# Values and the second half of the queries moved from ahead of the attention into it

## What was changed

The class row's and the tiles' keys and the queries 0 to 3 are computed first, with two of the four value items; the other two value items and queries 4 to 7 become fill of attention units 0 to 2, where all four score steps of a unit now stand at its start and the exponentials are placed by a table. The low parts of panels 5 to 8 move from VectorE (one instruction of 128x2048) to GpSimd (four of 128x512), where those of 9 on already were; VectorE keeps panels 2 to 4. TensorE waits for the key panel's low part by itself. From panel 4 on the two first buffers of the ring change places, so that panel 4 takes the keys' buffer and panel 5 the values'.

```diff
@@ -743,10 +744,11 @@
 
 UNIT = [(0, 0), (1, 0), (2, 0), (0, 1), (1, 1), (2, 1), (3, 0), (3, 1)]
 UNITS = len(UNIT)
+FIRST_UNITS = 3
 
 KEY_PARTS = (slice(0, 2), slice(2, 4))
 CLS = NB
-VECTOR_SPLITS = range(F_PANEL - 1)
+VECTOR_SPLITS = range(Q_PANEL + 3)
 
 STATS = {"ns": "n", "ms": "m"}
 ITEMS = ("x", "cv", "cvt", "ck", "ckt", "v", "k", "q", "o", "oc", "y", "f", "fc")
@@ -765,43 +767,50 @@
 
     x = lambda tile: [("x", tile, 0), ("x", tile, 1)]
     y = lambda tile: [("y", tile, 0), ("y", tile, 1)]
-    s = [("ns", 2), ("n", 2), ("ns", 3), ("cv",), ("n", 3)] + x(2) + [("kp", 0)] + x(3) + [("kp", 1)]
-    s += [("split", 2), ("v", 0), ("cvt",), ("v", 1), ("low", 2), ("ck",)]
-    s += [("v", 2), ("ckt",), ("v", 3), ("split", 3), ("low", 3), ("k", 0)]
-    s += [("split", 4), ("k", 1)]
-    s += [("low", 4), ("split", 5)]
-    s += [("q", 0), ("low", 5), ("q", 1), ("split", 6), ("q", 2), ("low", 6), ("q", 3)]
-    s += [("split", 7), ("q", 4), ("sums", 6), ("low", 7)]
-
     o = lambda b, half, *panels: [("o", p, b, half) for p in panels]
+    s = [("ns", 2), ("n", 2), ("ns", 3), ("ck",), ("kp", 0), ("n", 3)] + x(2) + [("kp", 1)] + x(3) + [("split", 2)]
+    s += [("cv",), ("ckt",), ("cvt",), ("low", 2), ("k", 0), ("split", 3), ("k", 1), ("q", 0), ("low", 3), ("q", 1)]
+    s += [("split", 4), ("q", 2), ("low", 4), ("q", 3), ("v", 0), ("v", 1)]
+
     fill = {
-        (0, 1): [("q", 5)], (0, 2): [("sums", 7)], (0, 3): [("split", 8)],
-        (1, 1): [("q", 6), ("low", 8)], (1, 2): [("sums", 8)], (1, 3): [("oc", 0)],
-        (2, 0): [("q", 7)], (2, 1): [("oc", 1)], (2, 2): [("split", 9)], (2, 3): [("low", 9), ("oc", 2)],
-        (3, 0): o(0, 0, 0), (3, 1): o(0, 0, 1) + [("sums", 9)], (3, 2): o(0, 0, 2), (3, 3): o(0, 0, 3) + o(1, 0, 0),
-        (4, 0): [("oc", 3)], (4, 1): o(1, 0, 1), (4, 2): o(1, 0, 2) + [("ms", CLS)], (4, 3): o(1, 0, 3) + o(2, 0, 0) + [("m", CLS)],
-        (5, 0): y(CLS)[:1], (5, 1): o(2, 0, 1), (5, 2): y(CLS)[1:] + o(2, 0, 2), (5, 3): o(2, 0, 3) + o(0, 1, 0),
-        (6, 1): o(0, 1, 1), (6, 2): o(0, 1, 2), (6, 3): o(0, 1, 3) + [("ms", 0)] + o(1, 1, 0),
-        (7, 0): [("m", 0)], (7, 1): o(1, 1, 1), (7, 2): o(1, 1, 2) + y(0)[:1], (7, 3): o(1, 1, 3) + [("ms", 1)] + o(2, 1, 0),
-        (8, 0): y(0)[1:] + [("m", 1)], (8, 1): o(2, 1, 1) + [("split", 10), ("low", 10)] + y(1)[:1],
+        (0, 0): [("v", 2), ("sums", 6)], (0, 1): [("v", 3), ("split", 5)], (0, 2): [("low", 5), ("q", 4)],
+        (1, 0): [("split", 6)], (1, 1): [("low", 6), ("q", 5)], (1, 2): [("split", 7), ("sums", 7), ("q", 6)], (1, 3): [("low", 7)],
+        (2, 1): [("q", 7)], (2, 2): [("split", 8), ("oc", 0), ("sums", 8)], (2, 3): [("oc", 1)],
+        (3, 0): o(0, 0, 0) + [("low", 8)], (3, 1): o(0, 0, 1), (3, 2): [("split", 9), ("oc", 2)],
+        (3, 3): o(0, 0, 2) + [("low", 9), ("sums", 9)],
+        (4, 0): o(0, 0, 3), (4, 1): o(1, 0, 0, 1), (4, 2): [("oc", 3)] + o(1, 0, 2) + [("ms", CLS)], (4, 3): o(1, 0, 3) + [("m", CLS)],
+        (5, 0): y(CLS)[:1] + o(2, 0, 0), (5, 1): o(2, 0, 1), (5, 2): y(CLS)[1:] + o(2, 0, 2), (5, 3): o(2, 0, 3),
+        (6, 0): o(0, 1, 0), (6, 1): o(0, 1, 1), (6, 2): o(0, 1, 2), (6, 3): o(0, 1, 3) + [("ms", 0)],
+        (7, 0): o(1, 1, 0) + [("m", 0)], (7, 1): o(1, 1, 1), (7, 2): o(1, 1, 2) + y(0)[:1], (7, 3): o(1, 1, 3) + [("ms", 1)],
+        (8, 0): y(0)[1:] + o(2, 1, 0) + [("m", 1)], (8, 1): o(2, 1, 1) + [("split", 10), ("low", 10)] + y(1)[:1],
         (8, 2): o(2, 1, 2) + y(1)[1:], (8, 3): o(2, 1, 3) + [("ms", 2)] + o(3, 0, 0),
+    }
+    first_exponentials = {
+        (0, 0): (0,), (0, 1): (1,), (0, 2): (2,), (0, 3): (3,), (1, 0): (), (1, 1): (0, 1), (1, 2): (2, 3), (1, 3): (),
+        (2, 0): (), (2, 1): (0, 1), (2, 2): (2,), (2, 3): (3,), (3, 0): (),
     }
     for u in range(UNITS + 1):
         for j in range(4):
             quarter = 4 * u + j - 1
             exponentials = [("ex", quarter // 4, quarter % 4)] if 0 <= quarter < 4 * UNITS else []
+            if u < FIRST_UNITS or (u == FIRST_UNITS and j == 0):
+                exponentials = [("ex", u, k) for k in first_exponentials[u, j]]
             turns = [("t", u - 1, j)] if u >= 1 else []
             late = 1 if u == 2 else 0
-            if u < UNITS:
-                s += {0: [("sc", u, 0), ("sc", u, 1)], 1: [], 2: [("sc", u, 3)], 3: []}[j]
-            s += exponentials + turns if j == 0 else turns + exponentials
+            if u < FIRST_UNITS:
+                s += [("sc", u, k) for k in range(4)] if j == 0 else []
+                s += turns + (exponentials if j < 3 else [])
+            else:
+                if u < UNITS:
+                    s += {0: [("sc", u, 0), ("sc", u, 1)], 1: [], 2: [("sc", u, 3)], 3: []}[j]
+                s += exponentials + turns if j == 0 else turns + (exponentials if j < 3 else [])
             if u >= 2 and j == 0:
                 s += [("pv", u - 2)]
             if u >= 2 and j == 1:
                 s += [("am", u - 2)]
             if u >= 1 and j == 1:
                 s += [("on", u - 1), ("rb", u - 1)]
-            if u < UNITS and j == 1:
+            if FIRST_UNITS <= u < UNITS and j == 1:
                 s += [("sc", u, 2)]
             if u >= 2 and j == 1 + late:
                 s += [("al", u - 2)]
@@ -809,6 +818,8 @@
                 s += [("tl", u - 2)]
             if u >= 1 and j == 3:
                 s += [("a", u - 1), ("ac", u - 1)]
+            if j == 3:
+                s += exponentials
             s += fill.get((u, j), [])
     last = UNITS - 1
     s += [("pv", last), ("m", 2)] + o(3, 0, 1) + [("am", last), ("al", last)] + o(3, 0, 2) + [("tl", last)]
@@ -822,7 +833,7 @@
 
 def banks_of(seq):
 
-    attention = range(seq.index(("q", 4)), len(seq) - [step[0] for step in seq][::-1].index("pv"))
+    attention = range(seq.index(("v", 0)), len(seq) - [step[0] for step in seq][::-1].index("pv"))
     bank, before, latest, turn = {}, {}, {}, 0
     for i, step in enumerate(seq):
         if step[0] in ITEMS:
@@ -838,7 +849,10 @@
 
 def place_of(panel):
 
-    return panel % RING if panel < F_PANEL else RING if panel == F_PANEL else (panel - 1) % RING
+    if panel < RING or panel == F_PANEL:
+        return min(panel, RING)
+    place = panel % RING if panel < F_PANEL else (panel - 1) % RING
+    return {0: 1, 1: 0}.get(place, place)
 
 
 def panel_of(step):
@@ -1314,7 +1328,10 @@
                     pe.wait_ge(item_taken, ITEM[BEFORE[step]] + 1)
                 panel = panel_of(step)
                 if panel is not None:
-                    pe.wait_ge(split_low, panel + 1)
+                    if panel == K_PANEL:
+                        pe.wait_ge(mem["key_panel_low"], 1)
+                    else:
+                        pe.wait_ge(split_low, panel + 1)
                     W = (wh[place_of(panel)], wl[place_of(panel)])
                 if kind in ("x", "y"):
                     _, tile, half = step
@@ -1327,7 +1344,7 @@
                                                    xn[NORMS[norm] % 2][0:rows, c:c + P], ident[0:rows, 0:rows])
                 elif kind in ("cv", "ck"):
 
-                    if kind == "cv":
+                    if kind == "ck":
                         pe.wait_ge(mem["early_low"], 2)
                         pe.wait_ge(mem["tokens_evicted"], STEPS)
                     last = three(bank[:, 0:KVW], lambda k, i: C[k][:, i, 0:1].broadcast_to([P, P]), lambda k, i: W[k][:, i, :])
@@ -1369,7 +1386,7 @@
                 if kind in ITEMS:
                     item(step)
                 elif kind == "kp":
-                    pe.wait_ge(split_low, K_PANEL + 1)
+                    pe.wait_ge(mem["key_panel_low"], 1)
                     pe.wait_ge(mem["early_low"], 6)
                     key_part(step[1], KEY_PARTS[0])
                 elif kind == "sc":
```

More of the change, by code:

```diff
@@ L258, in prelude @@
         low_ready = sem("p_low_ready")
-        p1_low = sem("p_second_panel_low")
-        mem["tokens_multiplied"], mem["tokens_evicted"], mem["early_low"], mem["rows_turned"] = multiplied, evicted, low_ready, turned
+        key_low = sem("p_key_panel_low")
+        mem["tokens_multiplied"], mem["tokens_evicted"], mem["early_low"], mem["rows_turned"], mem["key_panel_low"] = (
+            multiplied, evicted, low_ready, turned, key_low)
         def tile_parts(t, half):
@@ L417, in _ @@
             pool.wait_ge(mem["split_high"], 2)
-            pool.wait_ge(p1_low, 1)
+            pool.wait_ge(key_low, 1)
             G_.tensor_tensor(mem["w0"][:, 1].rearrange("p i n -> p (i n)"), mem["stage"][0][:],
@@ L666, in _ @@
                                     mem["w1"][:, 0].rearrange("p i n -> p (i n)").bitcast(F32),
-                                    ALU.subtract).then_inc(p1_low, 1)
+                                    ALU.subtract).then_inc(key_low, 1)
                 if i == LOW_AFTER:
```

## What the kernel has to compute

```python
h = tok(log_dt, Lambda, W, 1024)                       # (32, 128, 1024)
h = concat([cls, h], axis=1)
n = layernorm(h)
q, k, v = n @ wq.T, n @ wk.T, n @ wv.T                 # 32 heads of 32; 8 key heads, each for 4 query heads
q, k = q*cos + rotate_half(q)*sin, k*cos + rotate_half(k)*sin
attn = softmax(causal(q @ k.T / sqrt(32)))
h = h + (attn @ v) @ wo.T
h = h + layernorm(h) @ W_q.T                           # W_q = sum(alphas * bases)
```

## Baseline

| | before |
|---|---|
| median of three runs | 340.91 us (339.5 to 341.61) |
| the profiled execution | 341.11 us |
| its span, slowest core | 339.3 us |
| TensorE busy | 270.7 us, 80% |
| VectorE busy | 213.3 us, 63% |
| ScalarE busy | 164.2 us, 48% |
| GpSimd busy | 156.6 us, 46% |
| granted TensorE clock, slowest core | 0.925 |

### One profiled run, no edit

How to read it: one execution, slowest core, us unless ns; L and a number is a source line. 1 busy time by engine, 2 the same in 40 slices (tenths; PEclk the granted TensorE clock), 3 DMA queues, 4 the chain that set the end, 5 groups by cost and what they waited for, 6 DMA issues and landing times.

```text
span 339.3 us, 7669 instructions; the slowest of 8 cores (332.9 to 339.3 us)
## 1 busy us (share of the span) xinstructions
PE 270.7 (80%) x3084; PEld 242.0 (71%) x3084; DVE 213.3 (63%) x371; ACT 164.2 (48%) x446; POOL 156.6 (46%) x129
## 2 busy tenths in 40 slices
PE   0026667648599999998367979998889899999996
PEld 0026567647499998886245748788778689999996
DVE  1999988999752466639515479697788575531111
ACT  2986727356715022233265398789679726030000
POOL 3496799899700028377903557200000252950000
PEclk9998779787879999999559979999999999999999
DMA  6906989754591297300330210300000030411111
GB/s 198 360 20 249 352 258 306 211 173 112 124 261 50 98 228 297 124 0 2 125 124 0 81 44 3 125 2 2 0 3 3 0 120 6 156 47 35 48 46 48
DMA packets 17203, 37.66 MB, mean 111 GB/s; under 512 B 9840, under 2 KB 12432, under 8 KB 13840
## 3 DMA queue, kind: packets, MB, share of 16 engines
q1 hardware_dynamic: 15872, 28.76, 27.7%
q0 software_dynamic: 1152, 8.39, 7.0%
q10 hardware_dynamic: 144, 0.02, 0.0%
HBM read 24.57 MB, written 8.40 MB: 97 GB/s over the span
## 4 chain that ended last, share of the span: by engine, by line
PE 60%; POOL 14%; DVE 9%; issue 7%; ACT 6%; DMA 3%; DVEq 0%; POOLq 0%; ACTq 0%; SPq 0%
PE pI L1295 30%; PE pS L1295 16%; POOL work L413 4%; POOL work L414 4%; PE pT L1397 3%; PE pO L1414 2%; PE pS L1386 2%; DMA logdt<-in_log_dt 2%; DMA stage<-in_panels 2%; PE pW L696 2%; ACT pr L1123 1%; POOL rs L1075 1%; PE pW L716 1%; POOL wsum L1053 1%; POOL phase L391 1%
## 5 line engine op out<-in xcount | busy, mean ns | idle before, releaser
L1123 ACT ACTIVATE pr<-pr,top 128x128 f32<-128x128 f32 x128 | 49.6, 395 | 7.0 <-DVE top L1241 7.0
L696 PE MATMUL pW<-pick,base 128*128 128x32 bf16 x768 | 21.2, 185 | 29.7 <-POOL pick L367 23.0
L1075 POOL TENSOR_TENSOR rs<-rs,rope 128x512 f32<-128x512 f32 x10 | 20.7, 2068 | 48.6 <-DVE KT L1193 25.4
L696 PEld LDWEIGHTS pW<-pick,base 128*128 128x128 bf16 x768 | 20.6, 102 | 30.0 <-POOL pick L367 23.0
L1295 PE MATMUL pI<-w,th 128*128 128x256 f32 x176 | 33.6, 290 | 1.3 <-DVE x L1280 1.0
L1280 DVE TENSOR_TENSOR x<-pI,x 128x256 f32<-128x256 f32 x37 | 15.6, 420 | 30.4 <-PE pI L1295 30.3
L716 PE MATMUL pW<-work 128*64 128x64 f32 x512 | 22.4, 249 | 14.7 <-POOL work L413 4.4
L716 PEld LDWEIGHTS pW<-work 128*64 128x64 f32 x512 | 20.2, 162 | 16.7 <-issue 9.9
L1397 PE MATMUL pT<-ident,pr 128*128 128x128 f32 x128 | 20.9, 287 | 12.3 <-ACT pt L1135 11.9
L1135 ACT ACTIVATE pt<-pT 128x512 f32<-128x512 f32 x32 | 18.8, 589 | 24.2 <-PE pT L1397 17.4
L1295 PEld LDWEIGHTS pI<-w,th 128*128 128x128 f32 x176 | 27.2, 191 | 2.2 <-DVE x L1280 1.7
(11 more groups left out here) (237 smaller groups left out, 817.9 us busy)
## 6 DMA issues: line engine op xcount, KB each, us to landing
stage<-in_panels SPq DMA_DIRECT2D x10, 1024.0 KB, 7.1
base<-in_bases POOLq DMA_DIRECT2D x8, 1024.0 KB, 7.4
wf<-wfs SPq DMA_DIRECT2D x4, 1024.0 KB, 8.4
stage<-wf SPq DMA_DIRECT2D x4, 1024.0 KB, 4.9
x<-x_tok SPq DMA_DIRECT2D x4, 512.0 KB, 12.0
out_tokens<-x SPq DMA_DIRECT2D x16, 128.0 KB, 1.9
x_tok<-xk SPq DMA_DIRECT2D x10, 128.0 KB, 3.6
wfs<-x_tok SPq DMA_DIRECT2D x2, 512.0 KB, 4.5
```

Of the source, the lines that this page charges most:

```text
L696: last = nc.tensor.matmul(pW[n % 2 if n < LATE else 1][:, i, OB * b:OB * (b + 1)], base[n % NBASE][:, b, P * i:P * (i + 1)], pick[:, NPART ...
L1075: nc.gpsimd.tensor_tensor(both(rs[r % 2][:]), both(rs[r % 2][:]), sin, ALU.mult).then_inc(sin_done, 1)
L1123: last = nc.scalar.activation(v, v, ACT.Exp, scale=-1.0, bias=top[par][:, 4 * j + m:4 * j + m + 1], accum_out=sums[par][:, 4 * j + m:4 * j ...
```

## A guess before measuring

TensorE was taken to bound the kernel wherever its inputs are ready. Moving work behind the first scores wins 16 us at best; the engines' waits take back about 5 us, leaving 11 us: 330 us, between 321 and 339.

## Measured

Change in run time: -4.5%.

The kernel takes 325.37 us (median of four runs, 325.01 to 325.97) where the one before takes 340.90 us beside it: a ratio of 0.9551, 95% interval 0.9517 to 0.9585. That is 15.5 us, within the range and 4.6 us beyond the point forecast. Some executions run longer, with a few cores at a lower clock, and the ratios leave them out: two of four with panel 8's copy moved alone and one of five with the low parts back on VectorE.

A forecast was written before the change was run, and what follows sets the result against it.

The forecast's parts named there:

- the range: Whole kernel: predicted time between 321 and 339 us.
- the point forecast: Whole kernel: predicted time of 330 us, from a gain of 11 us.
- TensorE idled 14.0 us and lost clock: First to fourth unit's scores: 14.0 us idle and at least 2.4 us of slow clock can be won.
- ready work was missing: First to fourth unit's scores: TensorE lacks ready work, working only 35.22 of 49.20 us.
- the late panel load in the chain: Chain between first and fourth unit's scores: a 5.73 us panel load, issuable only after earlier low parts and sums.
- First scores near 142 us, the fourth unit's at 184 us: Attention's start: first scores 11.2 us earlier, near 142 us; fourth unit's scores at 184 us instead of 202.2.
- the best case: Up to the fourth unit's scores: 16 us won, with the class item paid later.
- the engines' waits on each other: Stretch filled by the change: waits take back about a third, 5 us, leaving 11 us.
- its term for the slow clock: First to fourth unit's scores: 2.4 us less TensorE work, a query item taking 7.81 us against 5.44 at full clock.
- the class item's 1.85 us: First to fourth unit's scores: one class item of 1.85 us moves behind them and is paid later.
- The other side: GpSimd's queue holds up the last queries: fourth unit's scores no earlier than 206 us, kernel 345 us; slower 0.08.

## Review

### Why the prediction held, and the step that was mis-sized

The main cause of the 15.5 us is the work that was moved. Two value items and a query item stood ahead of attention, where TensorE was full; now they run behind the first scores, where it used to idle 14.0 of the 49.2 us up to the fourth unit's scores (the stretch, below). With these three items alone put back in front, and every other part of the change kept, the kernel took 335.27 us, 0.9825 of the time before instead of 0.9551: 9.3 us of the gain. About 4 us more, between 1.9 and 6.0 by the interval, were one blocked step: in the kernel before, ScalarE's high copy of panel 8 waited 6.20 us for its load with exponentials and an eviction behind it, and moving this copy alone in the old kernel gave 0.9884 (0.9823 to 0.9945). What is left of the 15.5 us, some 2 us, lies within the intervals.

Point by point:

- **That TensorE idled 14.0 us and lost clock between the first and the fourth unit's scores, and that this could be won.** It was: the idle time there fell to 3.3 us and the mean clock went from 0.80 to 1.00. The prediction gave as reason that ready work was missing, and named the late panel load in the chain. Both were real, and the work is the larger: with the blocked copy gone but the items still in front, 9.0 us of idle time and a clock of 0.87 remained.
- **First scores near 142 us, the fourth unit's at 184 us.** Measured 140.1 and 183.2 us. Counting items at their length in the trace (5.76 us for two value items, 5.44 us for a query item) was enough. The extra 1.6 us of the front are no more than executions differ by: in three traces of kernels that are the same up to the first scores, these came at 138.1, 138.8 and 139.9 us on the mean of the eight cores.
- **That 16 us is the best case, and that the engines' waits on each other take back a third of it, 5 us.** The best case is the step that was mis-sized, in its term for the slow clock. That term was 2.4 us, the excess of one query item, which put TensorE's work in the stretch at 42 us. It measured 39.86 us: of the 35.2 us of before, with 11.2 us moved in and 1.85 us moved out, 35.2 + 11.2 - 1.85 - 39.86 = 4.7 us of slow clock came back on the slowest core. Even the class item's 1.85 us was a length at a low clock; one takes 0.98 us in the kernel after. The waits came out near the 5 us: TensorE idled 3.3 us in the stretch (1.6 us for ScalarE, 1.3 us for a rotary product), and between the fourth and the eighth unit's scores 1.8 us more than before (51.30 - 47.11 against 49.20 - 46.85 us). That is in part luck, as they were not where the prediction had them. GpSimd was expected at 27.08 + 3 x 5.0 = 42 us of work in the stretch and had 32.92 of 43.2 us: some 5 us of its sums fell ahead of the first scores or behind the fourth, and two rotary products took 1.3 us each instead of 3.2, as no low part on VectorE held them any more. And the longest wait, 2.35 us behind the fourth scores, was for the low part of panel 9, which GpSimd makes in both kernels; behind it the clock fell, another 1.8 us that the sum did not have.
- **The other side: GpSimd's one queue holds up the last queries.** The fourth unit's scores waited 1.3 us for it, and came at 183.2 us. With the low parts of four panels back on VectorE the ratio was 0.9549 and these scores came within 0.6 us of where they were. The low part costs more on GpSimd, 4.57 us in one piece (128x2048, in the prelude) against 2.27 us on VectorE, but GpSimd, busy for 32.92 of 43.2 us, had the time. The Trainium skill, "GPSIMD Engine Reference", section "Elementwise — side-by-side cycle accounting", gives 4497 and 2293 ns for a two-input addition of 2048 columns; the trace agrees.

Two behaviours of the chip were at work. ScalarE kept its order: an eviction whose input was ready at 165.6 us started at 172.25 us, behind a copy that waited for a DMA and the exponentials after it. The Trainium skill, "Perfetto Trace Analysis", section "Tensor Engine Instruction (MATMUL, LD_WEIGHTS)", calls ScalarE, VectorE and GpSimd strict first-in, first-out; for ScalarE the trace agrees. And idle time costs more than itself: between 165 and 170 us TensorE worked for 0.57 us and the granted clock was 0.50, the 1.2 GHz level, and the query item that followed took 7.81 us where 5.44 us is the length at 2.4 GHz. The Trainium skill, "TensorE: Matmul & The Clock Gate", section "What's actually happening", names these two levels, with the lower one for an idle array; the trace agrees.

Placing scores and exponentials anew was worth 0.2% with the items moved (0.9572 against 0.9551) and perhaps 0.5% with them in front, both within the intervals.

### What to carry to other kernels

Where the bounding engine is full in one stage and waits in the next, look for work that only the later part of that next stage needs (here values and half of the queries), and move it behind the stage's first step; count it by item lengths, and add what the clock gives back. The longest single wait in a trace is not the measure of the gain: taking away a 7.4 us wait in the old kernel gave 4 us and left 9.0 us of idle time to other waits, while 11.2 us of moved work gave 9.3 us. In a queue that keeps its order, put a step that waits for a load no earlier than its data will be there, or everything behind it waits too. And put a step whose result the bounding engine needs some work ahead of that need: the low part of panel 9, a quarter of a unit ahead of its item, cost 2.35 us of waiting and 1.8 us of slow clock in the kernel after. Moving it was not tried.

### What the runs showed of the hardware

A rotary product of 128x512 on GpSimd takes 1.29 us, but 3.24 us when VectorE makes a low part (two inputs and an output in SBUF) at the same time. The kernel after, GpSimd's timeline and then VectorE's:

```profile
119.58 3.24 POOL L1089 TENSOR_TENSOR rs<-rs,rope 128x512 f32<-128x512 f32 x1 [2.13 <-DVE rs L1203]
...
125.02 1.29 POOL L1089 TENSOR_TENSOR rs<-rs,rope 128x512 f32<-128x512 f32 x1 [0.82 <-DVE rs L1203]
```

```profile
119.39 2.27 DVE L1228 TENSOR_TENSOR wl<-stage,wh 128x2048 fp32r<-128x2048 f32 x1
```

VectorE's instruction began first and ended at 121.66 us; GpSimd's ended 1.16 us later, about its own length alone. So it was held for all of VectorE's instruction, not slowed in part. The kernel before shows four more such products, of 3.21 to 3.27 us, two of them in the stretch that the change fills, and with the low parts back on VectorE in the kernel after a GpSimd copy of 128x512 took 2.54 us instead of 0.61. The Trainium skill, "SBUF — State Buffer", section "SBUF: two separate sides", says that such a pair shares an exclusive lock for a whole instruction; the trace agrees. A low part on VectorE thus holds up GpSimd's queue by some 2 us beside its own time, which the busy columns show as GpSimd's work.
